# Attention sums of eight blocks added on VectorE instead of GpSimd, and a new order of calls

## The chip, the cores and the metric

The program runs on the 8 cores of one Trainium2 chip: every core runs the same instructions on its own data, and no core waits for another. A core has five engines that run beside each other and meet only at semaphores: TensorE (PE in the profile, with PEld for its weight loads), VectorE (DVE), ScalarE (ACT), GpSimd (POOL) and SyncE (SP), which issues the DMAs. Each engine takes its instructions strictly in the order in which the program lists them. The metric is the device time of the slowest core in microseconds (us); lower is better.

## What is computed

Two layers of a state-space mixer (Mamba-2), a feed-forward block with ternary weights, an attention without a score matrix (an exponentially weighted running sum), and a mixture of 16 small experts, with a layer norm after each. The change touches the third block. Of the reference:

```python
R = (_time_interp(x, EPS_R) @ Wr.T + br)          # K and V in the same way
e = jnp.exp(jnp.clip(W + K, -20.0, 10.0))
past_attention = jnp.cumsum(e * V, axis=1)
past_energy = jnp.cumsum(e, axis=1)
eu = jnp.exp(jnp.clip(U + K, -20.0, 10.0))
A = shift(past_attention) + eu * V                # numerator
B = shift(past_energy) + eu                       # denominator
out = (jax.nn.sigmoid(R) * (A / B)) @ Wo.T + bo
```

`shift` moves by one token. The cumulative sums run over time, separately for each of 1024 features.

## The kernel before, in words

A sequence of 1024 tokens belongs to four cores. Each core computes the mixer and the feed-forward block for the whole sequence (in two tiles of 512 tokens, `t` or `n`, and in chunks of 128, `g` = 0 to 15 over the two layers), and the attention's output and the experts for its own 256 tokens only.

The attention has two halves. Tokens that may lie before the own ones are six chunks `i` of 128: `keys(i, h)` on TensorE, `key_weights` on ScalarE (exp), `clip_weights` on VectorE, and `gather(i, h)` on TensorE, which adds the weighted rows for half `h` of the features; `past()` (VectorE) waits for all twelve gathers, and then `past_sums` (ScalarE) and `past_values` (VectorE) make of them one number a feature, `prev[:, f, 0]` for the numerator; for the denominator it is `twice`. The own 256 tokens go by eight blocks `f_` of 128 features. One block is: `own_block` (TensorE: V, K and R), `own_now` and `own_past` (ScalarE: the two exponentials and a tanh), `clip_own`, `weigh_values` and `scan_own` (VectorE). `w4[f_]` holds four rows of 256 tokens: e*V, e, eu*V, eu; `scan_own` makes the running sums of the first two in `run[f_]`. GpSimd's `join_own` then adds both rows of `run` to rows 2 and 3 of `w4` in one instruction. From here the block goes on as `own_inverse` (ScalarE: ln and exp, one over the denominator with its past), `gate_own` (VectorE), `out_own` (VectorE: adds `prev` to the numerator and multiplies), `att_out` (TensorE, four passes into `p_att`).

TensorE's order also holds `stay_warm`, a 128x128 product that nobody reads, put where the engine would stand idle.

The order of work is written out by hand at the end of each engine's part: a list of some 80 to 260 calls. An instruction that waits holds up all that is behind it on its engine. Besides the attention, the prediction speaks of these calls: on GpSimd `masked(g)`, `decayed(g)` and `fade(g)` (for chunk g: the masked decay matrix `mt`, the scaled inputs `xdec`, the state scaled for the next step `faded`), `add_input(t)` (writes `hx`), `hidden_squares`, `hidden_sum` (`hsq`) and `ffn_input` (`X1`); on ScalarE `age_rows`, `high_rows` (two copies for the keys' decay) and `decays(n)` (exp of the summed decays of tile n, which `decayed` and `fade` of its four chunks need).

Of the kernel before, what the change touches and what calls it, by code (L numbers as in the profile page):

```python
# [20 lines left out]
ALU = mybir.AluOpType  # L21
# [53 lines left out]
def program(nc, d):  # L75
    with ExitStack() as ctx:
# [11 lines left out]
        def sems(names):  # L88
# [154 lines left out]
         prods_ready, run_ready, ab_ready, gate_ready, lden_ready, inv_ready, oatt_ready, att_step,  # L243
         x3_ready) = sems("mixk mixv vt_f vt keys_f ew_raw ew gathered prod_st am prev_st prev xo own_mix k_f r_f kw_f bv eu ev "
                                     "er_raw keep clipped prods run ab gate_o lden inv oatt att_st x3")
# [56 lines left out]
        def _(pool):  # L302
# [124 lines left out]
            diagonal(0)  # L427
# [3 lines left out]
            steps(2)  # L431
            carried_taps(0)
# [5 lines left out]
            gated_wout(0)  # L438
            fade(1)
            masked(2)  # L440
            decayed(2)
            fade(2)
            diagonal(1)
            masked(3)
            fade(3)
            decayed(3)
            steps(4)
            steps(5)
            steps(6)
            masked(4)  # L450
            fade(4)
            decayed(4)
            gated_wout(1)
            decayed(5)
            masked(5)
            fade(5)
            decayed(6)
            fade(6)
            masked(6)
            steps(7)  # L460
            steps(8)
            steps(9)
            fade(7)
            masked(7)
            decayed(7)
            steps(10)
            steps(11)
            masked(8)
            decayed(8)
            decayed(9)  # L470
            masked(9)
            fade(9)
            decayed(10)
            add_input(0)
            fade(10)
            add_input(1)
            masked(10)
            carried_taps(1)
            steps(12)
            masked(11)  # L480
            fade(11)
            decayed(11)
            steps(13)
            steps(14)
            masked(12)
            fade(12)
            decayed(12)
            decayed(13)
            masked(13)
            steps(15)  # L490
            masked(14)
            decayed(14)
            fade(13)
# [4 lines left out]
            ffn_input(0)  # L498
            decayed(15)
            masked(15)  # L500
            fade(15)
            make_late()
            ffn_input(1)
# [3 lines left out]
            join_own(0)  # L507
            join_own(1)
            join_own(2)
            join_own(3)  # L510
            join_own(4)
            join_own(5)
            join_own(6)
            join_own(7)
# [4 lines left out]
        def _(pe):  # L519
# [300 lines left out]
            stay_warm(p_out)  # L820
            project_dt(0)
            project_x(0, 0)
            stay_warm(p_out)
            project_x(0, 2)
            project_x(0, 1)
            differences(0)
            stay_warm(p_out)
# [14 lines left out]
            project_dt(1)  # L842
            project_x(1, 0)
            chunk_back(0)
            chunk_front(1)
            project_x(1, 1)
            project_x(1, 2)
            chunk_front(2)
            chunk_back(1)
            turn_y(0)  # L850
            differences(3)
            project_out(0)
            chunk_front(3)
            chunk_back(2)
            turn_y(1)
            project_z(1, 0)
            project_out(1)
            project_z(1, 1)
            turn_y(2)
            chunk_back(3)  # L860
            project_out(2)
            chunk_front(4)
            differences(4)
            turn_y(3)
            sums(1)
            chunk_front(5)
            project_out(3)
            differences(5)
            chunk_back(4)
            chunk_front(6)  # L870
            differences(6)
            turn_in(2)
            chunk_back(5)
            project_dt(2)
            turn_y(4)
            project_x(2, 0)
            chunk_front(7)
            project_out(4)
            project_x(2, 2)
            turn_y(5)  # L880
            project_x(2, 1)
            differences(7)
            chunk_back(6)
            differences(8)
            sums(2)
            project_out(5)
            differences(9)
            chunk_back(7)
            mean_weight(1)
            turn_y(6)  # L890
            project_z(2, 0)
            chunk_front(8)
            project_out(6)
            project_z(2, 1)
            chunk_front(9)
# [3 lines left out]
            chunk_front(10)  # L899
            differences(10)  # L900
            chunk_back(9)
            turn_in(3)
            differences(11)
            chunk_front(11)
            turn_y(8)
            project_x(3, 0)
            project_out(8)
            project_x(3, 1)
            project_dt(3)
            turn_y(9)  # L910
            chunk_back(10)
            project_x(3, 2)
            project_z(3, 0)
            project_out(9)
            chunk_back(11)
            turn_y(10)
            project_z(3, 1)
            differences(12)
            chunk_front(12)
            project_out(10)  # L920
            sums(3)
            chunk_front(13)
            turn_y(11)
            differences(13)
# [11 lines left out]
            ffn_up(0, 2)  # L936
            project_out(12)
            ffn_down(0, 0)
            ffn_down(0, 1)
            ffn_up(0, 3)  # L940
            chunk_back(14)
            ffn_down(0, 2)
            ffn_sums(0, 0)
            turn_y(13)
            ffn_sums(0, 1)
            ffn_down(0, 3)
            stay_warm(flat4(p_diff), G)
            project_out(13)
            chunk_back(15)
            stay_warm(flat4(p_diff), G)  # L950
            turn_y(14)
            stay_warm(flat4(p_diff), G)
            project_out(14)
            x2_turn(0)
            turn_y(15)
            stay_warm(flat4(p_diff), G)
# [122 lines left out]
        def _(act):  # L1079
# [82 lines left out]
            def tables(name):  # L1162
                act.preload_act_table_set(name + "_and_others")  # L1163
# [1058 lines left out]
```

## Time and profile before

| what | value |
| --- | --- |
| times of the runs shown | 202.59, 222.87, 223.77 us; median 222.87 |
| the profiled execution, whole | 202.42 us |
| its span on the slowest core | 200.6 us (all cores 199.7 to 200.6) |
| busy share of the span | TensorE 94%, weight loads 75%, VectorE 78%, ScalarE 62%, GpSimd 46% |
| instructions | 3832 |

The profile is one execution. The span runs from the first to the last instruction of a core; the whole time is 1.8 us longer. A timeline row gives the start, the busy time, the engine, the line of the program, the operation with what it writes and reads, the number of merged instructions, and in brackets the idle time ahead of it with what ended that. TensorE's share holds the fillers and is no measure of useful work.

### The profile page before, as it was taken

The numbers are of one execution on the slowest core, as the hardware profiler recorded it, in microseconds if no ns is written. First come the engines' busy times: TensorE is split into PE (matmuls) and PEld (weight loads), VectorE is DVE, ScalarE is ACT, GpSimd is POOL, SyncE is SP. The second block draws the span as 40 slices with busy tenths as digits, with TensorE's granted clock in tenths as the row PEclk, the third lists the DMA queues.
The fourth block names the chain that finished last, engine by engine and source line by source line (L and its number), as shares of the span: only waits on it lengthen the run. The fifth ranks groups of instructions, "written<-read, shape, count | busy, mean of one in ns | idle before, by whom it ended". The sixth has DMA issues, their size and how long they took to land.

```text
span 200.6 us, 3832 instructions; the slowest of 8 cores (199.7 to 200.6 us)
## 1 busy us (share of the span) xinstructions
PE 188.5 (94%) x1148; PEld 150.7 (75%) x1148; DVE 155.7 (78%) x445; ACT 124.4 (62%) x300; POOL 92.8 (46%) x128
## 2 busy tenths in 40 slices
PE   7999999999999999899999998999999999797990
PEld 3657877977768977677799875788876889786890
DVE  3298589869699888994899866188759989985983
ACT  2259867963769767777664465664764656954430
POOL 0562568679557449736679806610005552200000
PEclk9999999999999999999999999999999999999998
DMA  4599991000000000000000000000000000000000
GB/s 87 141 259 292 271 329 47 2 3 0 0 5 0 0 0 0 5 2 0 0 3 2 0 5 0 0 0 3 2 0 0 3 0 0 5 0 0 0 3 26
DMA packets 3707, 7.50 MB, mean 37 GB/s; under 512 B 1507, under 2 KB 1763, under 8 KB 3559
## 3 DMA queue, kind: packets, MB, share of 16 engines
q1 hardware_dynamic: 3687, 7.26, 12.6%
q8 instruction: 10, 0.16, 0.3%
q14 instruction: 10, 0.08, 0.1%
HBM read 7.12 MB, written 0.13 MB: 36 GB/s over the span
## 4 chain that ended last, share of the span: by engine, by line
PE 52%; DVE 14%; issue 12%; POOL 8%; ACT 8%; DMA 2%; SPq 1%; DVEq 0%; POOLq 0%; ACTq 0%
PE p_diff L580 5%; PE p_y L610 4%; PE turn L718 3%; PE turn L573 3%; PE turn L557 3%; DMA cst<-in_cst 2%; PE p_out L632 2%; DVE w L1771 2%; PE p_ds L614 2%; PE turn L731 2%; ACT w L1265 2%; DVE acc L1547 2%; PE p_ds L809 2%; PE p_gt L675 2%; POOL X L369 2%
## 5 line engine op out<-in xcount | busy, mean ns | idle before, releaser
L1547 DVE SCALAR_TENSOR_TENSOR acc<-turn,par,acc 128x511 f32<-128x511 f32 (+2 forms) x36 | 26.4, 743 | 2.0 <-ACT acc L1125 1.3
L336 POOL TENSOR_TENSOR mt<-gm,L 128x512 f32<-128x512 f32 x16 | 20.3, 1271 | 15.0 <-DVE gm L1557 11.8
L395 POOL TENSOR_TENSOR w<-run,w 128x512 f32<-128x512 f32 x8 | 10.8, 1356 | 31.6 <-DVE run L1779 31.6
L1163 ACT ACT_TABLE_LOAD x16 | 20.5, 1283 | 0.3
L310 POOL TENSOR_TENSOR st<-a,cst 128x512 f32<-128x512 f32 x16 | 16.5, 1040 | 8.0 <-PE p_diff L580 4.6
L580 PE MATMUL p_diff<-st,cst 128*128 128x512 f32 x32 | 16.7, 603 | 0.2 <-POOL st L310 0.2
L610 PE MATMUL p_y<-xdt,mt 128*128 128x64 f32 x128 | 16.1, 269 | 0.4 <-POOL mt L336 0.4
L610 PEld LDWEIGHTS p_y<-xdt,mt 128*128 128x128 f32 x128 | 15.6, 192 | 0.5 <-issue 0.5
L1138 ACT ACTIVATE L<-p_diff 128x512 f32<-128x512 f32 x16 | 9.5, 591 | 5.6 <-PE p_diff L580 5.5
L345 POOL TENSOR_TENSOR xdec<-xdt,decay 128x256 f32<-128x256 f32 x16 | 10.4, 655 | 4.2 <-DVE btok L1562 4.2
L557 PE MATMUL turn<-u,win 128*128 128x512 f32 x24 | 12.1, 600 | 0.0
L1125 ACT ACTIVATE acc<-turn,par 128x512 f32<-128x512 f32 x12 | 9.3, 775 | 3.3 <-PE turn L557 3.3
L354 POOL TENSOR_TENSOR faded<-state,decay 128x256 f32<-128x256 f32 x14 | 8.7, 624 | 4.9 <-DVE state L1583 4.9
L632 PEld LDWEIGHTS p_out<-wout,yT 128*128 128x128 f32 x64 | 9.0, 191 | 2.2 <-ACT yT L1185 1.8
L605 PEld LDWEIGHTS p_y<-diag,xs 128*128 128x128 f32 x64 | 9.6, 191 | 1.2 <-issue 0.5
L1779 DVE TENSOR_TENSOR_SCAN run<-keep,w 128x514 f32<-128x514 f32 x8 | 10.3, 1288 | 0.2
L614 PE MATMUL p_ds<-xdec,btok 128*128 128x256 f32 x32 | 10.4, 407 | 0.0
L632 PE MATMUL p_out<-wout,yT 128*128 128x128 f32 x64 | 10.0, 279 | 0.2 <-ACT yT L1185 0.2
L731 PEld LDWEIGHTS turn<-vt,ew 128*128 128x128 f32 x72 | 9.3, 192 | 1.0 <-issue 0.7
L718 PE MATMUL turn<-watt,mix_k 128*128 128x512 f32 x18 | 9.4, 602 | 0.6 <-ACT ew L1242 0.6
L605 PE MATMUL p_y<-diag,xs 128*128 128x128 f32 x64 | 9.7, 274 | 0.0
L731 PE MATMUL turn<-vt,ew 128*128 128x129 f32 x72 | 9.6, 275 | 0.0
(291 smaller groups left out, 530.2 us busy)
## 6 DMA issues: line engine op xcount, KB each, us to landing
watt<-in_watt SPq DMA_DIRECT2D x1, 1536.0 KB
win<-in_win SPq DMA_DIRECT2D x2, 322.0 KB, 5.2
x<-in_x SPq DMA_DIRECT2D x2, 256.0 KB, 4.5
wvn<-in_wvn SPq DMA_DIRECT2D x1, 512.0 KB
wo<-in_wo SPq DMA_DIRECT2D x1, 512.0 KB
gproj<-in_gproj SPq DMA_DIRECT2D x1, 512.0 KB
uproj<-in_uproj SPq DMA_DIRECT2D x1, 512.0 KB
dproj<-in_dproj SPq DMA_DIRECT2D x1, 512.0 KB
```

Source lines behind the costliest of these rows:

```text
L310: v.tensor_tensor(st[g % 2][:, :, :], a[n % 2][:, c, :].unsqueeze(2).broadcast_to([P, NH, Q]), tri.unsqueeze(1).broadcast_to([P, NH, Q]), ...
L336: v.tensor_tensor(mt[g % 2][:, :, :], gm[g % 2][:, :].unsqueeze(1).broadcast_to([P, NH, Q]), L[g % 2][:, :, :], ALU.mult).then_inc(mt_read ...
L557: mm(turns[XBANK[i]][:, :], win[:, n // NT, lo:lo + P], u[:, :], start=True, stop=True).then_inc(x_full[i], 1)
L580: mm(p_diff[:, :, :], low, st[g % 2][:, :, :], start=True, stop=True).then_inc(diff_full, 1)
L605: mm(p_y[:, 0, 2 * i:2 * i + 2, :], xs[k][:, i, q], diag[:, n // NT, i, :], start=first(g) and i == 0, stop=False, skip_group_check=True)
L610: last = mm(p_y[:, 0, h, :], mt[b][:, h, :], xdt[b][:, h, :], start=False, stop=True, skip_group_check=True)
L614: mm(p_ds, btok[b][:, :], xdec[b][:, :, :], start=True, stop=True).then_inc(ds_full, 1)
L632: last = mm(p_o, yT[g % 2][:, i, :], wout[:, g // NK, i, :], start=(i == 0), stop=(i == 1))
L718: mm(p_keys[i][h], mix_k[:, k], watt[:, 0, n], start=True, stop=False)
L731: last = mm(m_at(f_), ew[i % 2][:, f_ * P:(f_ + 1) * P], vt[:, i, :], start=(i == 0 and f_ % FPB == 0), stop=(i == NPREV - 1), skip_group_ ...
L1163: act.preload_act_table_set(name + "_and_others")
L1547: v.scalar_tensor_tensor(acc[:, j, late:], turns[XBANK[i]][:, 0:TT - late], par[:, l, w:w + 1], acc[:, j, late:], ALU.mult, ALU.add).then_ ...
```

## The change

GpSimd's `join_own` is gone. VectorE gets two smaller functions in its place: `join_own`, which adds the running sum of the denominator (row 3), and `join_values`, which adds the running sum and `prev` to the numerator (row 2). `out_own` becomes a plain product. A new semaphore, `num_ready`, takes the place of `prev_ready` in front of it. The lists of calls of all four computing engines are written in a new order; the calls are otherwise the same (263 on TensorE before and after, with 56 fillers in each).

```diff
-            def join_own(f_):
-
-                pool.wait_ge(run_ready, f_ + 1)
-                v.tensor_tensor(w4[f_][:, 2:, 1:], run[f_][:, :, 0:OWN], w4[f_][:, 2:, 1:], ALU.add).then_inc(ab_ready, 1)
...
+            def join_own(f_):
+
+                dve.wait_ge(run_ready, f_ + 1)
+                v.tensor_tensor(w4[f_][:, 3, 1:], run[f_][:, 1, 0:OWN], w4[f_][:, 3, 1:], ALU.add).then_inc(ab_ready, 1)
+
+            def join_values(f_):
+
+                dve.wait_ge(prev_ready, 1)
+                dve.wait_ge(run_ready, f_ + 1)
+                v.scalar_tensor_tensor(w4[f_][:, 2, 1:], run[f_][:, 0, 0:OWN], prev[:, f_, 0:1], w4[f_][:, 2, 1:], ALU.add, ALU.add)\
+                    .then_inc(num_ready, 1)
...
             def out_own(f_):
 
-                dve.wait_ge(prev_ready, 1)
+                dve.wait_ge(num_ready, f_ + 1)
                 dve.wait_ge(gate_ready, f_ + 1)
-                v.scalar_tensor_tensor(w4[f_][:, 2, 1:], w4[f_][:, 2, 1:], prev[:, f_, 0:1], w4[f_][:, 3, 1:], ALU.add, ALU.mult)\
+                v.tensor_tensor(w4[f_][:, 2, 1:], w4[f_][:, 2, 1:], w4[f_][:, 3, 1:], ALU.mult)\
                     .then_inc(oatt_ready, 1)
```

Of the new order three places matter here. The first is VectorE, from the arrival of the past sums to the last own block. L1757 (L1744 after) is `past_values`, L1786 (L1785) `gate_own`, L1792 (L1791) `out_own`; before:

```order
L1771 SCALAR_TENSOR_TENSOR w<-p_out,bve,w 128x2x256
L1779 SCALAR_TENSOR_TENSOR run<-keep,w 128x514
L1757 TENSOR_TENSOR prev<-am,bvs 128x8
L1786 SCALAR_TENSOR_TENSOR w<-er,w 128x256 x2
L1792 SCALAR_TENSOR_TENSOR w<-w,prev 128x256 x2
L1786 SCALAR_TENSOR_TENSOR w<-er,w 128x256 x2
L1792 SCALAR_TENSOR_TENSOR w<-w,prev 128x256
```

And after the change, where L1772 is the new `join_own` and L1778 `join_values`:

```order
L1772 TENSOR_TENSOR w<-run,w 128x256
L1744 TENSOR_TENSOR prev<-am,bvs 128x8
L1772 TENSOR_TENSOR w<-run,w 128x256
L1778 SCALAR_TENSOR_TENSOR w<-run,prev,w 128x256
L1785 SCALAR_TENSOR_TENSOR w<-er,w 128x256
L1778 SCALAR_TENSOR_TENSOR w<-run,prev,w 128x256
L1785 SCALAR_TENSOR_TENSOR w<-er,w 128x256
L1778 SCALAR_TENSOR_TENSOR w<-run,prev,w 128x256
L1785 SCALAR_TENSOR_TENSOR w<-er,w 128x256
L1791 TENSOR_TENSOR w<-w 128x256 x3
```

All eight `join_values` and the last two `join_own` stand in this stretch; the other six `join_own` stand earlier, between the scans. `scan_own(6)` and `weigh_values(7)` now come ahead of `past()`.

The second place is GpSimd from the last step matrix (`st`) to the last chunk of the second layer; before:

```order
L310 TENSOR_TENSOR st<-a,cst 128x512
L336 TENSOR_TENSOR mt<-gm,L 128x512
L345 TENSOR_TENSOR xdec<-xdt,decay 128x256
L354 TENSOR_TENSOR faded<-state,decay 128x256 x2
L376 TENSOR_TENSOR hsq<-hid 128x512 x2
L380 TENSOR_TENSOR hsq<-hsq 128x512
L369 TENSOR_SCALAR X<-s,fmv,frs 128x128 x4
L345 TENSOR_TENSOR xdec<-xdt,decay 128x256
L336 TENSOR_TENSOR mt<-gm,L 128x512
L354 TENSOR_TENSOR faded<-state,decay 128x256
```

And after:

```order
L345 TENSOR_TENSOR xdec<-xdt,decay 128x256 x2
L354 TENSOR_TENSOR faded<-state,decay 128x256
L336 TENSOR_TENSOR mt<-gm,L 128x512 x2
L345 TENSOR_TENSOR xdec<-xdt,decay 128x256
L362 TENSOR_TENSOR hx<-h,x 128x512
L354 TENSOR_TENSOR faded<-state,decay 128x256 x2
L376 TENSOR_TENSOR hsq<-hid 128x512 x2
L380 TENSOR_TENSOR hsq<-hsq 128x512
L369 TENSOR_SCALAR X<-s,fmv,frs 128x128 x4
L354 TENSOR_TENSOR faded<-state,decay 128x256
L345 TENSOR_TENSOR xdec<-xdt,decay 128x256
L336 TENSOR_TENSOR mt<-gm,L 128x512
```

`add_input(1)` (L362) has come in ahead of `fade(13)` and `fade(14)`, and `fade(15)` has moved from behind the last `decayed` and `masked` to ahead of both.

The third place is ScalarE around `decays(3)` (`decay`), before:

```order
L1138 ACTIVATE L<-p_diff 128x512
L1185 ACTIVATE yT<-p_out 128x256
L1133 ACTIVATE decay<-turn 128x48
L1178 ACTIVATE junk,ss<-yg 128x256
L1092 ACTIVATE lss<-ss,eps 128x1
L1094 ACTIVATE r<-lss 128x1
```

And after:

```order
L1165 ACTIVATE junk,ss<-yg 128x256
L1079 ACTIVATE lss<-ss,eps 128x1
L1081 ACTIVATE r<-lss 128x1
L1172 ACTIVATE yT<-p_out 128x256
L1160 ACTIVATE ages_r<-ew 66x1024
L1120 ACTIVATE decay<-turn 128x48
L1125 ACTIVATE L<-p_diff 128x512
L1156 ACTIVATE dkr<-ew 66x1024
```

`decays(3)` now stands behind the squares and root of chunk 11 and behind `age_rows` (`ages_r`), which came some 40 instructions later before.

## Rows read from the trace of the kernel before

**Rows 1.** The page's head: the span of the slowest core.

```profile
span 200.6 us, 3832 instructions; the slowest of 8 cores (199.7 to 200.6 us)
```

**Rows 2.** Busy time by stretch: bounds, length, each engine's busy us, clock.

```profile
15.00:68.80 53.80, 53.44 (x335) 42.93 (x333) 44.86 (x125) 40.17 (x95) 35.33 (x46) 1.00 0.29 89
68.80:126.20 57.40, 54.89 (x344) 43.68 (x343) 47.48 (x145) 37.05 (x94) 37.01 (x53) 1.00 0.01 1
147.70:168.50 20.80, 20.66 (x118) 16.79 (x117) 19.77 (x28) 11.96 (x25) 8.33 (x7) 1.00 0.00 1
```

**Rows 3.** Timeline of VectorE, the own blocks (start, busy, line, operation).

```profile
147.69 0.43 DVE L1763 TENSOR_SCALAR w<-w 128x512 f32<-128x512 f32 x1 [3.46 <-ACT w L1253]
148.94 1.23 DVE L1779 TENSOR_TENSOR_SCAN run<-keep,w 128x514 f32<-128x514 f32 x1
...
150.52 0.75 DVE L1771 SCALAR_TENSOR_TENSOR w<-p_out,bve,w 128x512 f32<-128x512 f32 x1
151.19 0.71 DVE L1722 TENSOR_SCALAR ew<-ew 128x512 f32<-128x512 f32 x1
...
154.18 1.40 DVE L1779 TENSOR_TENSOR_SCAN run<-keep,w 128x514 f32<-128x514 f32 x1
```

**Rows 4.** The page's groups: GpSimd's joins.

```profile
L395 POOL TENSOR_TENSOR w<-run,w 128x512 f32<-128x512 f32 x8 | 10.8, 1356 | 31.6 <-DVE run L1779 31.6
```

**Rows 5.** Timeline of VectorE from `past()` to the last block.

```profile
168.53 0.55 DVE L1748 TENSOR_TENSOR prod<-turn,wvn 128x384 f32<-128x384 f32 x1
...
176.02 0.41 DVE L1786 SCALAR_TENSOR_TENSOR w<-er,w 128x256 f32<-128x256 f32 x1
176.36 0.48 DVE L1792 SCALAR_TENSOR_TENSOR w<-w,prev 128x256 f32<-128x256 f32 x1
176.75 0.41 DVE L1786 SCALAR_TENSOR_TENSOR w<-er,w 128x256 f32<-128x256 f32 x1
...
178.71 0.88 DVE L1792 SCALAR_TENSOR_TENSOR w<-w,prev 128x256 f32<-128x256 f32 x2
```

**Rows 6.** Timeline of ScalarE: the first and the last of 16 inverse instructions.

```profile
171.47 0.49 ACT L1265 ACTIVATE w<-w,twice 128x256 f32<-128x256 f32 x1
...
177.92 0.42 ACT L1267 ACTIVATE w<-w 128x256 f32<-128x256 f32 x1
```

**Rows 7.** Timeline of TensorE: the first own block, the fillers, the first `att_out`.

```profile
144.01 0.63 PE L745 MATMUL p_y<-own_mix,watt 128*128 128x256 f32 x2
...
167.98 3.96 PE L776 MATMUL turn<-cst 128*128 128x128 f32 x34
...
174.69 1.16 PE L768 MATMUL p_ds<-wo,w 128*128 128x128 f32 x8 [1.19 <-DVE w L1792]
```

**Rows 8.** Timeline of GpSimd, the last chunks of the second layer.

```profile
99.47 1.27 POOL L336 TENSOR_TENSOR mt<-gm,L 128x512 f32<-128x512 f32 x1 [1.75 <-DVE gm L1557]
...
103.35 0.61 POOL L354 TENSOR_TENSOR faded<-state,decay 128x256 f32<-128x256 f32 x1 [1.29 <-DVE state L1583]
...
108.80 3.63 POOL L369 TENSOR_SCALAR X<-s,fmv,frs 128x128 f32<-128x128 f32 x4
...
114.20 0.60 POOL L354 TENSOR_TENSOR faded<-state,decay 128x256 f32<-128x256 f32 x1
```

**Rows 9.** The chain that ended last: chunk 15's product behind GpSimd's work.

```profile
114.38 1.08 PE p_y L610 x8
```

**Rows 10.** Timeline of ScalarE: `decays(3)`, `age_rows`, and the third gelu of tile 1.

```profile
93.30 0.21 ACT L1133 ACTIVATE decay<-turn 128x48 f32<-128x48 f32 x1
...
116.70 1.04 ACT L1173 ACTIVATE ages_r<-ew 66x1024 fp32r<-66x1024 f32 x1
...
129.52 0.60 ACT L1209 ACTIVATE hid<-p_y 128x512 f32<-128x512 f32 x1 [0.94 <-PE p_y L666]
```

**Rows 11.** Core 7: TensorE's last products, then the clock (behind the busy time).

```profile
194.24 0.83 PE L809 MATMUL p_ds<-dproj,gu 128*128 128x128 f32 x6
...
197.00:198.00 1.00, 0.00 (x0) 0.71 0.00 0
```

More of the change, by code:

```diff
@@ L437, in _ @@
             decayed(1)
-            gated_wout(0)
+            diagonal(1)
             fade(1)
-            masked(2)
             decayed(2)
             fade(2)
-            diagonal(1)
+            masked(2)
+            decayed(3)
+            fade(3)
             masked(3)
-            fade(3)
-            decayed(3)
             steps(4)
@@ L498, in _ @@
             ffn_input(0)
+            fade(15)
             decayed(15)
             masked(15)
-            fade(15)
             make_late()
-            ffn_input(1)
             hidden_squares(1, 0)
@@ L506, in _ @@
             hidden_sum(1)
[L507 to L514, printed above, removed]
+            ffn_input(1)
             fade(0)
@@ L1039, in _ @@
             att_out(0)
+            stay_warm(turns[1])
             att_out(1)
+            stay_warm(turns[1])
+            att_out(2)
+            att_out(3)
             stay_warm(turns[1])
@@ L1044, in _ @@
             stay_warm(turns[1])
-            stay_warm(turns[1])
-            att_out(2)
-            att_out(3)
             att_out(4)
@@ L1380, in _ @@
             gated_rstd(9)
+            between(11)
             tables("silu")
+            silu_x1(3)
             leave(3, 2)
+            squares(10)
             silu_z(3, 0)
[L1384 to L1385 removed]
+            silu_z(3, 1)
             silu_bc(3)
+            silu_x0(3)
+            tables("natural_log_exp")
             take_y(10)
[L1388 to L1390 removed]
+            between(12)
             gated_rstd(10)
[L1392 to L1394 removed]
             squares(11)
             gated_rstd(11)
+            take_y(11)
+            age_rows()
+            decays(3)
             between(13)
+            high_rows()
             ffn_scales(0)
             between(14)
+            between(15)
             squares(12)
[L1401 to L1402 removed]
             ffn_high(0)
@@ L1963, in _ @@
             convolution(1, 1, 1)
+            chunk_back(0)
             chunk_front(2)
@@ L2005, in _ @@
             residual(6)
-            thresholds(2)
-            ternary(0)
-            chunk_front(9)
             chunk_back(8)
             residual(7)
+            chunk_front(9)
             stats(3)
+            thresholds(2)
             normed(3)
+            ternary(0)
+            chunk_back(9)
             chunk_front(10)
-            chunk_back(9)
-            chunk_front(11)
             residual(8)
@@ L2029, in _ @@
             convolution(3, 2, 2)
+            ternary(1)
             chunk_back(11)
```

395 lines of the change are left out of this document (199 added, 196 removed).

## The prediction

> **What bounds the kernel now.** I read the page's head first: the slowest core's span is 200.6 us [rows 1], the profiled execution took 202.42 us in all, so 1.8 us lie around the span, and I keep them. Of the three runs shown one took 202.59 us, like the profiled execution, and two took 223 us, which makes the median 222.87; the sum below is made against 202.42 and is meant for executions like that one.
>
> Then the busy times by stretch [rows 2]. From 15.0 to 68.8 us TensorE is busy for 53.44 of 53.80 us: a new order can give back at most 0.4 us there. From 68.8 to 126.2 us it is busy for 54.89 of 57.40, so 2.5 us of idle are there to be won, and the chain of waits runs over other engines. From 147.7 to 168.5 us VectorE is busy for 19.77 of 20.80 and TensorE for 20.66: the own blocks fill both. The reader is to see that GpSimd, which the change relieves, is busy for 8.33 us there and limits nothing, while VectorE, which gets the work, has one us left.
>
> The timelines give the order of the end. VectorE starts the own blocks at 147.69, after 3.46 us of idle [rows 3], and `past()` at 168.53 [rows 5]; TensorE's last gather is over just after 168.0, where its fillers begin [rows 7]. ScalarE begins the inverses at 171.47 and ends them at 177.92 + 0.42 = 178.34, which is 6.87 us for eight or 0.86 a block [rows 6]. VectorE follows with a gate and an output for each block and ends at 178.71 + 0.88 = 179.59 [rows 5]. From there to the end, 21.0 us, nothing is moved that matters.
>
> **The change, part by part.** (a) *Up to `past()`.* From 147.69 to 168.53 VectorE takes 20.84 us. It now has six `join_own` more there. No row shows an add of two 128x256 operands in SBUF on VectorE; the nearest are the gate (0.34 from start to start, 176.02 to 176.36) and the output, which also reads a scalar per feature (0.39, 176.36 to 176.75) [rows 5]. I take 0.34 for an add without such a scalar and 0.39 with one; 0.48, the longest busy time, is the bound above. Six by 0.34 is 2.0 us. `weigh_values(7)` now comes ahead of `past()`, 0.67 us (150.52 to 151.19), and `clip_weights(3, 0)` goes into the 3.46 us of idle, some 0.4 us [rows 3]. GpSimd's joins no longer get in the way: a scan took 1.23 us alone and 1.40 beside a join (three like that, 0.5 us), a clip of past weights 0.71 us, 0.3 more than the 0.43 of a clip of the same size (a second such stretch, 0.6 us together) [rows 3]. That is 2.0 + 0.7 - 0.4 - 1.1 = +1.2 us. Against it, clip, weigh and scan of one block now stand less often right behind each other; 0.1 us for each of eight is my estimate, -0.8. On the other side `past()` waits for the gathers. TensorE has the same products between the first own block (144.01) and the last gather, but now turns x2 ahead of two gathers and so comes to the first own block some 0.5 us later (estimate). Both sides then meet at +0.3; bounds 0 and +1.2.
>
> At this place a rule can be weighed against the rows. Scan and join overlapped, and the scan lost 0.17 us [rows 3]; a join takes 1.36 us [rows 4]. The Trainium skill, SBUF — State Buffer, section "Who interferes with whom", says that VectorE and GpSimd share a pair of ports and that whichever comes second is blocked for the other's whole instruction. By the rows the removal returns 1.1 us; by the rule, with every join in VectorE's way, it would return up to 8 x 1.36 = 10.9.
>
> (b) *From the past sums to the last output.* A block costs VectorE a gate and an output now, 0.34 + 0.39 = 0.73 us, less than ScalarE's 0.86, so VectorE waits for ScalarE. After the change it is `join_values` 0.39, gate 0.34 and a plain product 0.34, 1.07 us: VectorE sets the pace, and 8 x (1.07 - 0.86) = 1.7 us are added. Some 0.5 us come back, since the first `join_values` and the last `join_own` run while the first inverse is awaited: +1.2. With 0.34 for all adds it is +0.8, with 0.48 for the new ones +1.9. `att_out` waits for it, then all the rest.
>
> (c) *`decays(3)` on ScalarE.* It ran at 93.30; now the squares and the root of chunk 11 and `age_rows`, 1.04 us [rows 10], stand ahead of it: some 1.8 us later (estimate). Queued behind it on GpSimd are `decayed` and `fade` of chunk 12 and with them `masked(13)` and `masked(14)`. GpSimd had 1.75 us of idle before `masked(14)` and 1.29 before `fade(14)` [rows 8]. The latter is filled by `add_input(1)`, an add of the size of `mt`, 1.27 us; the former takes most of the 1.8. I put what is left at `fade(14)` at +0.75; bounds 0 and 1.8.
>
> (d) *`fade(15)`*, 0.60 us [rows 8], now stands ahead of `decayed(15)` and `masked(15)`, and chunk 15's product in the chain waits for that mask [rows 9]: +0.6 with nothing to cover it. All GpSimd work from `fade(14)` to there is back to back (3.63 us of X1 alone).
>
> (e) *Second feed-forward tile.* The third gelu waited 0.94 us for TensorE [rows 10], because a down projection stood ahead of that up projection; now it stands behind. The fourth then waits behind `values_turn(0)`. I take -0.4; bounds -0.9 and 0. `ffn_input(1)` goes behind `hidden_sum(1)`; it is 3.6 us like its twin [rows 8] and is needed only behind the root of the hidden sums, so I cost it at nothing; uncovered it would be the whole 3.6.
>
> (f) *All else in the mixer* (convolutions, projections, the ternary weights moved elsewhere): the same instructions, 0; bounds -2.0, most of the idle of rows 2, and +2.0, the same amount newly opened.
>
> Sum: 0.3 + 1.2 + 0.75 + 0.6 - 0.4 + 0 = +2.45, so 202.42 + 2.45 = 204.9 us, 1.2% slower. A measurement of this kernel tells about 2% (4 us) from no change; this is within it.
>
> **Rivals.** *Slower by TensorE's clock.* Between the fillers and the first `att_out` TensorE stands idle for 1.19 us now [rows 7], and the clock stays at its full level, 2.4 GHz. On core 7 the last product ended at 194.24 + 0.83 = 195.07, and the mean of 0.71 in the stretch from 197 puts the fall to 0.50 (1.2 GHz) at 197.4, 2.35 us later [rows 11]. After the change one filler of 20 is gone (3.96 / 17 = 0.23 us [rows 7]) and three `join_values` stand ahead of the first output, so the gap is about 1.7 us if gathers and `past()` meet as now. But `scan_own(6)` and `weigh_values(7)` have come ahead of `past()`: if they make it start 0.7 us or more after the last gather, the gap reaches 2.35. At half clock an `att_out` takes about 0.9 us for 0.45 and its six fillers 2.7 us, 9.9 in all, against 6.5 in which VectorE delivers: up to 3.4 us. Time 204.9 + 2.7 = 207.6. The Trainium skill, TensorE: Matmul & The Clock Gate, Part 1, says the same: throttled is the default, and activity releases it.
>
> *Slower by the mixer.* Both `project_z(2, .)` now stand ahead of `chunk_front(8)`, and `ternary(0)` ahead of `chunk_back(9)` on VectorE. If each stalls TensorE by an us or two, (f) is at its bound: 206.9.
>
> *No change.* (c) finds more idle than I count and the mixer gives back a little: 0.3 + 1.2 + 0.6 - 0.9 - 0.5 = +0.7, 203.1.
>
> *Faster.* The new order wins nearly all idle of 68.8 to 126.2 and the joins held VectorE more than I see: 202.4 - 4.5 = 197.9. Rows 2 allow 2.9 us at most, so it needs both. By the rule on ports alone: 204.9 + 1.1 - 10.9 = 195.1; the rows speak against it, 3 in 100.
>
> **How the numbers follow.** The forecast 0.52, no change 0.22, the clock 0.10, the mixer 0.10, faster 0.06 with the rule's share in it. Of the forecast's own spread 0.03 lies beyond 206.5, which is 2% over 202.42. So: faster by over 2% 0.06, within 2% 0.52 + 0.22 - 0.03 = 0.71, slower by over 2% 0.10 + 0.10 + 0.03 = 0.23. The range 201.0 to 207.5 leaves out the 0.06 that is faster and about half of the two slow rivals, 0.10 to 0.12.
>
> **What would show it.** (a) `past()` about as late after the first clip as now, the scans at 1.23 us throughout. (b) VectorE without idle between past sums and last output, 1.07 us a block, and the last output 12.3 us after `past()` instead of 11.06. (c) `decays(3)` near 95 us, `fade(14)` near 104. (d) 0.6 us between X1 and the last `xdec`. (e) a gelu wait below 0.5 us. The prediction is wrong if the new adds run far from 0.34 to 0.39 us, if `past()` moves by over 1.2 us, or if the first 95 us differ by more than 2.

## The result: 225.06 us, and the profile after

| | before | after |
| --- | --- | --- |
| executions | 202.59, 222.87, 223.77, 202.64, 223.45 us | 224.86, 225.48, 224.92, 225.12, 225.06 us |
| median | 222.87 us | 225.06 us |
| ratio given | | 1.1115, interval 1.1055 to 1.1175 |
| span of the slowest core in the profile | 200.6 us | 222.9 us |

The prediction, 204.9 us within 201.0 to 207.5, is wrong. The ratio sets executions in which some cores had a reduced TensorE clock, the only ones that the changed kernel had, against those of before in which none had; both kernels have executions of about 223 us, and what follows is about how often, and why.

The view of the cores of the changed kernel says it at once (span, mean granted clock):

```profile
core 0: 204.1 us, clock 0.983
core 1: 203.0 us, clock 0.998
core 2: 222.9 us, clock 0.861
core 3: 222.2 us, clock 0.858
core 4: 222.9 us, clock 0.862
core 5: 221.1 us, clock 0.863
core 6: 222.0 us, clock 0.864
core 7: 221.4 us, clock 0.864
```

Cores 0 and 1 run the same instructions as the others, at full clock, in 203 to 204 us. On the other three pairs of cores the clock is lower from 14 us on. The view by stretches of core 2 (bounds, length, then the busy us of TensorE, weight loads, VectorE, ScalarE and GpSimd, the granted clock, DMA share, GB/s):

```profile
10.00:14.00 4.00, 4.00 (x13) 2.08 (x14) 3.40 (x14) 3.22 (x9) 2.19 (x3) 1.00 1.06 235
14.00:20.00 6.00, 6.00 (x28) 4.43 (x27) 5.96 (x13) 4.58 (x10) 4.15 (x10) 0.82 0.95 301
100.00:110.00 10.00, 10.00 (x59) 8.38 (x59) 6.71 (x26) 7.47 (x20) 5.30 (x6) 0.81 0.00 0
160.00:172.00 12.00, 12.00 (x54) 9.27 (x53) 6.94 (x15) 4.75 (x12) 0.00 (x0) 0.81 0.00 1
174.00:180.00 6.00, 6.00 (x30) 4.40 (x29) 5.76 (x11) 4.30 (x12) 0.00 (x0) 1.00 0.00 0
```

TensorE was busy throughout (4.00 of 4.00 us from 10 us on) when the clock fell at 14 us to 0.81, which is neither of its two levels of 2.4 and 1.2 GHz, and it was as busy (6.00 of 6.00) behind the rise. On all six cores it fell between 13.9 and 14.5 us and rose between 172.5 and 173.5. Between them TensorE paces the kernel, and the span grows by some 19 us (medians of 222.8 and 204.0 over all runs of this kernel). The Trainium skill, TensorE: Matmul & The Clock Gate, Part 1, names a peak-current limit that takes the clock to 13/16, 1.95 GHz. The level agrees, 13/16 being 0.8125; the Trainium skill has it fall on a whole die and last as long as the load does, and here it fell on pairs of cores (cores 2 and 3 without 0 and 1 of their die) and ended under load.

Core 1, at full clock, is the one to set against the rows of before. The attention on its VectorE (start, busy time, line, operation, count, idle time ahead):

```profile
149.35 0.43 DVE L1750 TENSOR_SCALAR w<-w 128x512 f32<-128x512 f32 x1 [0.48 <-ACT w L1240]
...
151.70 2.34 DVE L1766 TENSOR_TENSOR_SCAN run<-keep,w 128x514 f32<-128x514 f32 x2
153.96 0.40 DVE L1772 TENSOR_TENSOR w<-run,w 128x256 f32<-128x256 f32 x1
154.28 0.42 DVE L1750 TENSOR_SCALAR w<-w 128x512 f32<-128x512 f32 x1
...
169.57 0.54 DVE L1735 TENSOR_TENSOR prod<-turn,wvn 128x384 f32<-128x384 f32 x1
...
173.17 0.48 DVE L1778 SCALAR_TENSOR_TENSOR w<-run,prev,w 128x256 f32<-128x256 f32 x1
173.56 0.41 DVE L1785 SCALAR_TENSOR_TENSOR w<-er,w 128x256 f32<-128x256 f32 x1
173.90 0.48 DVE L1778 SCALAR_TENSOR_TENSOR w<-run,prev,w 128x256 f32<-128x256 f32 x1
...
181.19 0.75 DVE L1791 TENSOR_TENSOR w<-w 128x256 f32<-128x256 f32 x2
```

And its TensorE: the last chunk's product, the first own block, and the first `att_out`, which answer to [rows 9] and [rows 7]; then ScalarE's `decays(3)` and the third and fourth gelu of the second tile, which answer to [rows 10]; last GpSimd's X1, `fade(15)` and last mask, which answer to [rows 8]:

```profile
115.12 1.07 PE L597 MATMUL p_y<-xdt,mt 128*128 128x64 f32 x8 [0.58 <-POOL mt L336]
...
145.95 0.38 PE L732 MATMUL p_y<-own_mix,watt 128*128 128x256 f32 x1
...
175.99 0.71 PE L755 MATMUL p_ds<-wo,w 128*128 128x128 f32 x4 [1.40 <-DVE w L1791]
```

```profile
94.34 0.20 ACT L1120 ACTIVATE decay<-turn 128x48 f32<-128x48 f32 x1
...
129.37 0.60 ACT L1196 ACTIVATE hid<-p_y 128x512 f32<-128x512 f32 x1 [0.47 <-PE p_y L653]
131.06 0.60 ACT L1196 ACTIVATE hid<-p_out 128x512 f32<-128x512 f32 x1 [1.09 <-PE p_out L653]
```

```profile
108.45 4.16 POOL L369 TENSOR_SCALAR X<-s,fmv,frs 128x128 f32<-128x128 f32 x4
112.58 0.61 POOL L354 TENSOR_TENSOR faded<-state,decay 128x256 f32<-128x256 f32 x1
...
113.72 1.26 POOL L336 TENSOR_TENSOR mt<-gm,L 128x512 f32<-128x512 f32 x1
```

Core 1 and the core of the rows of before start `differences(0)`, TensorE's product `p_diff<-st`, at the same time (13.15 and 13.14 us), so times can be compared directly. Its span is 203.0 - 200.6 = 2.4 us longer: at full clock the sum of +2.45 came out, though not by its terms (below).

### The profile page after: what moved, and what is told of

Read it like the earlier page. It is cut to its first block, busy times and chain, and to the rows that moved or that the text cites. A ratio compares the mean times of both kernels' runs of the same rounds, so it can differ in the third digit from the quotient of the medians.

```text
span 222.9 us, 3848 instructions; the slowest of 8 cores (203.0 to 222.9 us)
## 1 busy us (share of the span) xinstructions
PE 210.5 (94%) x1148; PEld 171.1 (77%) x1148; DVE 158.7 (71%) x461; ACT 123.8 (56%) x300; POOL 82.4 (37%) x120
## 4 chain that ended last, share of the span: by engine, by line
PE 80%; DVE 9%; issue 3%; ACT 3%; DMA 3%; SPq 1%; DVEq 0%; ACTq 0%
PE p_diff L567 8%; PE p_y L597 7%; PE turn L544 6%; PE p_ds L601 4%; PE p_out L619 4%; PE p_y L592 4%; PE turn L560 4%; PE turn L705 4%; PE p_y L590 3%; DMA win<-in_win 3%; PE turn L718 2%; DVE run L1766 2%; PE turn L662 2%; PE p_gt L662 2%; PE p_diff L763 2%
## 5 line engine op out<-in xcount | busy, mean ns | idle before, releaser
L567 PE MATMUL p_diff<-st,cst 128*128 128x512 f32 x32 | 19.6, 699 | 0.0
L597 PE MATMUL p_y<-xdt,mt 128*128 128x64 f32 x128 | 18.9, 299 | 0.0
L597 PEld LDWEIGHTS p_y<-xdt,mt 128*128 128x128 f32 x128 | 18.6, 224 | 0.0
L619 PEld LDWEIGHTS p_out<-wout,yT 128*128 128x128 f32 x64 | 10.6, 222 | 4.4 <-ACT yT L1172 2.2
L601 PE MATMUL p_ds<-xdec,btok 128*128 128x256 f32 x32 | 12.3, 471 | 0.0
L592 PEld LDWEIGHTS p_y<-diag,xs 128*128 128x128 f32 x64 | 11.3, 224 | 1.1
L705 PE MATMUL turn<-watt,mix_k 128*128 128x512 f32 x18 | 11.3, 718 | 0.8 <-ACT ew L1229 0.8
L592 PE MATMUL p_y<-diag,xs 128*128 128x128 f32 x64 | 11.3, 308 | 0.0
L1172 ACT ACTIVATE yT<-p_out 128x256 f32<-128x256 f32 x16 | 6.1, 378 | 8.8 <-PE p_out L610 8.8
L1229 ACT ACTIVATE ew<-turn 128x512 f32<-128x512 f32 x9 | 5.4, 595 | 9.2 <-PE turn L706 9.2
```

The source lines that it names most:

```text
L567: mm(p_diff[:, :, :], low, st[g % 2][:, :, :], start=True, stop=True).then_inc(diff_full, 1)
L592: mm(p_y[:, 0, 2 * i:2 * i + 2, :], xs[k][:, i, q], diag[:, n // NT, i, :], start=first(g) and i == 0, stop=False, skip_group_check=True)
L597: last = mm(p_y[:, 0, h, :], mt[b][:, h, :], xdt[b][:, h, :], start=False, stop=True, skip_group_check=True)
L601: mm(p_ds, btok[b][:, :], xdec[b][:, :, :], start=True, stop=True).then_inc(ds_full, 1)
L619: last = mm(p_o, yT[g % 2][:, i, :], wout[:, g // NK, i, :], start=(i == 0), stop=(i == 1))
L705: mm(p_keys[i][h], mix_k[:, k], watt[:, 0, n], start=True, stop=False)
```

## The experiments

A pair counts as fallen when the mean clock of its cores is under 0.95; fallen cores lie at 0.81 to 0.94, the others at 0.96 and above. The runs under one heading shared a chip; chips differ, so each run is read beside the kernel before on its chip.

**First chip: does the fall come by chance, and with which half of the change?**

> The changed kernel unaltered, to see how often and on which cores its TensorE clock falls to 0.81 at 14 us. Theory A (the fall is drawn anew in each execution, with the same odds for both kernels): some of the executions have all eight cores near 1.0 and take 204 to 206 us; cores at full clock have spans of 203 to 205 us. Theory B (the changed order of the first 14 us brings the fall): every execution has cores at 0.86 on the mean and takes 224 to 226 us.

> The kernel before, unaltered, listed core by core. Theory A: executions of 202.5 us and of 223 us as for the changed kernel, in the same proportion; in the long ones pairs of cores at 0.86, with spans of 220 to 222 us. Theory B: at least two of five executions at 202.5 us, where the changed kernel has none.

e3 keeps the order of before and moves the adds; only the gates and outputs behind `past_values` stand as in the change:

```diff
             scan_own(0)
             clip_own(1)
+            join_own(0)
             weigh_values(1)
...
             past()
             weigh_values(7)
             scan_own(7)
             past_values()
-            gate_own(0)
-            gate_own(1)
+            join_own(7)
+            join_values(0)
+            gate_own(0)
+            join_values(1)
+            gate_own(1)
```

> The order of before, with VectorE's two adds for a block in place of GpSimd's join. The first 140 us are those of before. By the terms (a) and (b) of the prediction 202.4 + 0.3 + 1.2 = 203.9 us where the clock stays full. Theory A: executions at 204 and at 225 us. Theory B: executions at 204 us as often as before has them at 202.5, since the first 14 us are those of before.

e4 is the changed kernel with GpSimd's `join_own` and the old `out_own`; the calls of the two adds leave VectorE's list:

```diff
             ffn_input(1)
+            join_own(0)
...
+            join_own(7)
             fade(0)
```

> The new order with GpSimd's join and the old output, no add on VectorE. By the terms (c), (d) and (e) of the prediction 202.4 + 0.75 + 0.6 - 0.4 = 203.4 us where the clock stays full. Theory A: executions at 203.4 and at 224 us. Theory B: every execution at 223 to 225 us, as the first 14 us are those of the changed kernel.

| run | pairs fallen | executions | span of cores at full clock, median |
| --- | --- | --- | --- |
| before, beside e1 to e4 | 10 of 68 | 202.19 to 203.75 (10), 222.35 to 223.4 (7) | 200.2 |
| e2, before once more | 14 of 56 | 202.12 to 203.18 (5), 222.34 to 228.92 (9) | 200.2 |
| e1, the changed kernel | 20 of 24 | 225.25 to 226.43 (6) | 203.9 |
| e3, arithmetic only | 10 of 32 | 205.28 to 208.65 (3), 224.99 to 226.78 (5) | 202.3 |
| e4, order only | 17 of 24 | 227.66 to 229.03 (6) | 206.1 |

Which pairs fall changes from execution to execution, but the odds are not the same: both theories had a part. The new order has 7 to 8 in 10 (the changed kernel 35 of 44 with its first five executions, 15 of 20), the old order 1.5 to 3 in 10, whichever engine adds. With four pairs, one is nearly always among the fallen, and the slowest core sets the time. By the cores at full clock, with the 1.8 us around the span, e3 takes 204.1 us, near the 203.9 expected, and e4 207.9, not 203.4: GpSimd's joins cost more in the new order than in the old (see the rivals below).

**Second chip: the first 16 us.** e5 puts the calls of before in front of the changed kernel's lists, e6 does the reverse. From TensorE and VectorE (GpSimd and ScalarE likewise):

```diff
             stay_warm(p_out)
+            stay_warm(p_out)
             project_dt(0)
+            project_x(0, 0)
             stay_warm(p_out)
             project_x(0, 2)
-            project_x(0, 0)
             project_x(0, 1)
...
             softplus_in(0)
-            softplus_out(0)
             stats(1)
+            softplus_out(0)
+            convolution(0, 0, 0)
+            convolution(0, 0, 1)
             convolution(0, 2, 0)
```

> The changed kernel, but the calls of the first 16 us stand in the order of before on all four engines. Theory S (what the engines do ahead of 14 us sets the odds of the fall to 0.81): it falls on about 2 in 10 pairs of cores as in the kernel before, where the changed kernel had 35 of 44, and some executions keep the full clock on all cores and take 205 to 206 us. Theory R (the odds belong to the rest of the program, through what the execution before it left): about 8 in 10 pairs, every execution at 224 to 226 us.

> The kernel before, but the calls of the first 16 us stand in the new order. Theory S: the clock falls on about 8 in 10 pairs and nearly every execution takes 222 to 224 us. Theory R: about 2 in 10 pairs as in the kernel before, and half of the executions at 202 to 203 us.

e7 and e8 take fillers out of the changed kernel: the five between `differences(0)` and `differences(1)`, and all eleven ahead of `differences(2)`.

```diff
             differences(0)
-            stay_warm(p_out)
...
-            stay_warm(p_out)
             differences(1)
```

> The changed kernel without the five fillers between the first two products of p_diff, about 1.1 us of TensorE's work just ahead of the fall. If the odds hang on how full TensorE is there, clearly under 8 in 10 pairs fall, and executions of 204 to 206 us appear. If they hang on the other engines or on the transfers, 8 in 10 and 225 us remain. TensorE waits there for GpSimd, so the span at full clock stays at 204 us.

> The changed kernel without the eleven fillers ahead of the third product of p_diff. If TensorE's work ahead of 14 us sets the odds, still fewer pairs fall than without five. The price may be a late rise from half clock at the start: one core at half clock from 8.1 to 15.0 us in the run of the order alone had a span 3.7 us longer than its neighbour; so 204 to 209 us where the clock does not fall later, and 225 us where it does.

| run | pairs fallen | executions | span of cores at full clock, median |
| --- | --- | --- | --- |
| before | 11 of 44 | 203.48 to 205.8 (3), 222.31 to 223.58 (8) | 200.2 |
| e5, new with the old start | 5 of 28 | 206.93, 206.96, 224.74 to 225.52 (5) | 204.1 |
| e6, old with the new start | 26 of 32 | 223.06 to 224.18 (8) | 201.0 |
| e7, no mid fillers | 21 of 24 | 224.78 to 226.0 (6) | 204.1 |
| e8, no early fillers | 0 of 24 | 208.63 to 210.6 (6) | 205.4 |

The odds go with the start: the first 16 us carry them from one kernel to the other, both ways. Core 3 of both kernels, stretch 8 to 14 us and the two us behind it, first after, then before (columns as above):

```profile
8.00:14.00 6.00, 5.98 (x28) 3.88 (x29) 4.22 (x16) 3.83 (x11) 2.82 (x3) 1.00 0.82 238
14.00:16.00 2.00, 2.00 (x12) 1.45 (x11) 2.00 (x4) 0.84 (x3) 2.00 (x5) 0.85 1.02 283
```

```profile
8.00:14.00 6.00, 5.83 (x29) 3.61 (x28) 3.66 (x15) 2.90 (x8) 4.53 (x9) 1.00 0.61 167
14.00:16.00 2.00, 2.00 (x12) 1.34 (x11) 1.93 (x4) 1.67 (x5) 1.12 (x2) 1.00 1.09 331
```

On this core TensorE is busy for 0.15 us more, VectorE for 0.56, ScalarE for 0.93, GpSimd for 1.71 less. But this core also started `differences(0)` 1.09 us earlier (12.05 against 13.14 us). Over all eight cores of both profiles only ScalarE (3.22 to 3.90 us after, 2.71 to 2.90 before) and GpSimd (2.04 to 2.89 after, 2.85 to 4.53 before) differ; VectorE (3.13 to 4.29 and 3.66 to 4.54) and the share of the transfers (0.60 to 0.88 and 0.60 to 0.89) overlap, and TensorE has 5.83 us in both on the mean (from 10 to 14 us alone 3.98 to 4.00 after and 3.83 before, on every core).

The five fillers of e7, just ahead of the fall, are not needed for it: without them TensorE was busy for 5.54 us from 8 to 14 us and 3.68 us from 10 to 14 us on the mean of the cores, less than before the change, at full clock, and 21 of 24 pairs fell. So TensorE's load there does not set the odds alone. ScalarE's goes with them in these runs (means of 2.7 to 2.8 us in before, e3 and e5; 3.4 to 3.7 in the changed kernel, e4, e6 and e7), but e15 below breaks the row with 2.84 us; a cause is not shown by it.

Without all eleven nothing fell. In e8 seven of eight cores ran at half clock around 10 to 14 us, at least one in each pair. The Trainium skill, TensorE: Matmul & The Clock Gate, Part 1, calls throttled the default, which activity releases; the trace agrees as far as the half clock came where the fillers were gone. Core 3, then core 7, which kept its clock:

```profile
10.00:13.00 3.00, 2.88 (x5) 1.25 (x6) 2.32 (x13) 1.28 (x4) 1.66 (x2) 0.66 0.98 216
```

```profile
10.00:13.00 3.00, 2.86 (x7) 0.95 (x5) 2.93 (x13) 2.62 (x7) 2.04 (x2) 1.00 1.01 264
```

The half clock and the waits that the fillers had covered cost 1.3 us of span (205.4 against 204.1 of e5 and e7), far less than the 19 us of a fall.

**Third chip: fillers or the other engines, and the kernel before with a lighter start.**

```diff
             stay_warm(p_out)
+            stay_warm(p_out)
             project_dt(0)
-            stay_warm(p_out)
             project_x(0, 2)
+            stay_warm(p_out)
             project_x(0, 0)
             project_x(0, 1)
             differences(0)
-            stay_warm(p_out)
```

This is e9; e10 is e5 with the fillers in the new places. e11 and e12 are the kernel before without all eleven, and without the first five:

```diff
             turn_in(0)
-            stay_warm(p_out)
...
-            stay_warm(p_out)
             project_dt(0)
```

> The changed kernel; only the eleven early fillers of TensorE stand where before has them (five, one behind the first projection, four), all else in the new order. If the places of the fillers set the odds of the fall to 0.81, about 2 in 10 pairs of cores fall. If the odds hang on VectorE, ScalarE and GpSimd working 1.3 us earlier beside TensorE, about 8 in 10 pairs fall and nearly all executions take 225 us.

> The complement: the start of before on all engines (as in e5), but TensorE's fillers where the change has them (four, one ahead of the first projection, five). Fillers as the cause: about 8 in 10 pairs fall. The other engines as the cause: about 2 in 10, as the 5 of 28 of e5.

> The kernel before without the eleven fillers ahead of the third product of p_diff. As in e8 no pair falls to 0.81 (0 of 24 there); a core may run at half clock between 10 and 15 us and lose up to 3.5 us. All executions then take 203 to 208 us, where half of those of before take 222 us. If e8 owes its steady clock to the rest of the new order, some pairs fall and executions of 222 us remain.

> The kernel before without the five fillers between the first turns and the first projection, the other six kept. If the odds follow the amount of work of TensorE in the first 10 us, fewer pairs fall than the 2 in 10 of before, and the half clock lasts shorter than in e11: executions of 202 to 205 us, seldom 222. If only all eleven together matter, the odds stay at 2 in 10.

| run | pairs fallen | executions | ratio to before, interval |
| --- | --- | --- | --- |
| before | 2 of 68 | 202.29 to 204.34 (16), 220.45 | |
| e9 | 2 of 24 | 206.62 to 207.24 (5), 215.74 | 1.0178, 1.0144 to 1.0212 |
| e10 | 0 of 24 | 207.09 to 207.55 (6) | 1.0194, 1.0163 to 1.0224 |
| e11 | 0 of 48 | 203.27 to 205.47 (12) | 1.0083, 1.0056 to 1.0109 |
| e12 | 0 of 24 | 204.64 to 206.98 (6) | 1.0143, 1.0096 to 1.0189 |

On this chip the clock hardly ever falls, so e9 and e10 do not tell their two theories apart, and the 0 of e11 and e12 say little. They tell what the rest of the change costs where no pair falls: 1.8 to 1.9%, 207.1 and 207.3 us in the median.

**Fourth and fifth chip.** e13 is the changed kernel again, e14 is e9 and e15 is e10; e16 leaves two of the first five fillers in the kernel before; e17 is e11 and e18 is e12.

> The changed kernel beside e14 and e15 on one chip. On the chip of e9 and e10 the clock of before fell on 2 of 68 pairs, so their 0 of 24 each says nothing yet. If this chip is like that one, the changed kernel falls on few pairs too, and its executions at full clock take 206.5 to 207.5 us against 202.6 to 203.4 of before; if the new start brings the fall on every chip, 8 in 10 pairs fall.

> As e9, the new order with the early fillers of TensorE where before has them. Beside e13: fillers as the cause, at most 3 in 10 pairs fall where e13 has 8 in 10. The other engines as the cause, as many as in e13.

> As e10, the old start with the new places of the fillers. Fillers as the cause: as many pairs fall as in e13. The other engines as the cause: at most 3 in 10.

> The kernel before with two of its five first fillers. If the odds follow TensorE's work in the first 10 us step by step, fewer pairs fall than in the kernel before on the same chip, and fewer cores go to half clock at the start than the 2 of 8 of e12: executions of 202 to 205 us. If two are too few to hold the clock, some cores lose 1 to 3 us, as in e12.

> The kernel of e11 (before without the eleven early fillers) on another chip, to see whether it keeps its clock where that of before falls. If the fillers are what fills TensorE up to the fall, 0 of all pairs fall again, all executions take 203 to 206 us, and on a chip where the clock of before falls on 1 or 2 in 10 pairs it beats both kernels in the median by 7 to 8%. If e11 owed it to its chip, as many pairs fall as in before, and 222 us appear.

> The kernel of e12 (before without the first five fillers) beside it. If the odds follow the amount of TensorE's work in the first 10 us, they lie between those of e17 and of e16 (5 of 48 on a chip with 10 of 68 for before), with executions of 202 to 207 us and now and then 222. If the five alone decide, none falls.

| run | pairs fallen | executions, median |
| --- | --- | --- |
| before, fourth chip | 10 of 68 | 222.51 |
| e13, the changed kernel | 19 of 32 | 225.22 |
| e14, old places of the fillers | 12 of 24 | 225.49 |
| e15, old start, new places of the fillers | 15 of 32 | 225.42 |
| e16, before with two of five | 5 of 48 | 205.28 |
| before, fifth chip | 17 of 44 | 223.37 |
| e17, before without eleven | 1 of 24 | 205.92 |
| e18, before without five | 1 of 24 | 205.44 |

Neither theory of e14 and e15 holds alone: with either half of the new start, half of the pairs fall, against 6 in 10 with both (8 in 10 were expected of e13) and 1.5 in 10 in the kernel before. So either half is enough to raise the odds; that the two together raise them further, these counts are too few to show. Which quantity brings the fall (the load of all engines together, the transfers beside it, when things meet) stays open. e17 and e18 show that the lighter start keeps the clock on a chip where the kernel before loses it on 17 of 44 pairs: medians of 205.9 and 205.4 us against 223.4 of before, 8% less; the changed kernel did not run on that chip and has 225 on others. On the third chip, where the clock of before hardly falls, e11 is 0.8% and e12 1.4% slower than before. e16 cannot be told from before in its odds (5 of 48 against 10 of 68).

What keeps the clock in e8, e17 and e18 is not settled either. In their profiles seven, six and five of the eight cores ran at half clock between 10 and 14 us, at least one in each pair; in that of e16, whose odds are not shown to be lower, one core did; in that of e7, where 21 of 24 pairs fell, none. As pairs with a core at half clock also kept their clock in e4 and e6, with all fillers in place (last section), the half clock itself may be what spares a pair, and not the load that is missing. No run parts the two.

## Why the prediction was wrong

**The step that failed.** Part (f) put all else in the mixer at 0 ("the same instructions, 0"), with bounds of 2.0 us, and the first part read from TensorE's busy 53.44 of 53.80 us that a new order can change little there. Both took the clock of that stretch as given. Its start was reordered too, and that raised the odds of the fall from 64 of 348 pairs (all executions of before with clocks by core) to 54 of 76; on the two chips that ran both kernels, from 34 of 192 to 39 of 56. A fall costs some 19 us, far outside the bounds of (f). Before it lay the choice to make the sum "against 202.42" and for "executions like that one", when two of the three times shown were 223 us: that the kernel has two kinds of executions was in view, and that a change could move the share of each was not asked. None of the rivals held it; the rival on the clock looked at the attention's tail, 160 us too late.

**The sum, at full clock.** On core 1, against the rows of before:

| step | predicted | measured |
| --- | --- | --- |
| (c) and (d), to the end of chunk 15's product | +0.75 + 0.6 | 115.12 + 1.07 = 116.19 against 115.46 [rows 9]: +0.73 |
| (e) to the end of the fourth gelu | -0.4 | 131.66 against 130.60: +1.06 in all, so +0.33 |
| (f) from there to the first clip of an own block | 0 | 149.35 against 147.69 [rows 3]: +1.66 in all, so +0.60 |
| (a) to `past()` | +0.3 | 20.22 instead of 20.84 us: -0.62 |
| (b) to the last output | +1.2 | 181.94 - 169.57 = 12.37 against 11.06 [rows 5]: +1.31 |
| rest | 0 | +0.07 |

They add up to +2.42 for a forecast +2.45, by luck: the errors of the terms cancel.

(a) came out under its lower bound of 0. `join_own` costs 0.32 to 0.34 us from start to start, as taken from the gate's row. What the removed joins give back was undersized: e3, in the old order, needs 21.26 us from the first clip to `past()` (147.28 to 168.54 on core 1) with seven adds more (2.3 us), so the joins had cost some 20.84 + 2.3 - 21.26 = 1.9 us and not 1.1. The other 1.04 us came from the new order: it has one product more there and one add and one clip less, about the same work, and none of the 0.90 us that VectorE waits in e3 ahead of its last clip of past weights. `scan_own(6)` stood ahead of `past()` before the change too; only `weigh_values(7)` came ahead, as the sum had it.

(b) is right in its parts: `join_values` 0.39 us from start to start (173.17 to 173.56), the gate 0.34, VectorE without idle time, 12.37 us for a forecast 12.3.

(c) and (d) together cost half of the forecast, at the place that it named: chunk 15's product, which waited 0.58 us for its mask. But (c) did not come out. `decays(3)` came 1.04 us later (94.34 against 93.30 [rows 10]) and not 1.8, `fade(14)` 0.37 (103.72 against 103.35 [rows 8]) and not 0.75, and X1 began 0.35 us earlier than before (108.45 against 108.80), as the squares and sums ahead of it took 0.7 us less. (d) did: from the end of X1 to the last `xdec` `fade(15)` takes 0.57 us. The rest is X1 itself, 4.16 us instead of 3.63, which was not forecast.

(e) has the wrong sign. The third gelu waited 0.47 us instead of 0.94, as forecast, but the fourth now waits 1.09 us, behind a down projection and `values_turn(0)`; in the kernel before it followed at once:

```profile
130.01 0.59 ACT L1209 ACTIVATE hid<-p_out 128x512 f32<-128x512 f32 x1
```

That the fourth would wait was seen, and priced by half of the third's gain; the sums of the hidden squares and the last down projection hang on the fourth.

(f) held a further loss of 0.60 us between that gelu and the first own block, inside its bounds.

**The rivals.** The gap of TensorE before `att_out(0)` was 1.40 us (about 1.7 in the forecast), and the clock held there. In e3 it was 2.00 us, less than the 2.35 of the rival; on its core 0 the clock then fell, at no cost to its span (202.4 us like core 1, which had the same gap and kept it). TensorE on core 0, and the clock:

```profile
175.41 1.82 PE L755 MATMUL p_ds<-wo,w 128*128 128x128 f32 x8 [2.00 <-DVE w L1791]
```

```profile
176.00:178.00 2.00, 2.00 (x11) 2.00 (x11) 2.00 (x7) 1.92 (x5) 0.00 (x0) 0.50 0.00 0
```

The rule on the ports was given 3 in 100 as a cause of a gain, by taking every join to stand in VectorE's way for its whole length. e4, with the joins in the new order, shows which of VectorE's instructions it touches. VectorE and GpSimd, core 1 of e4:

```profile
151.40 2.34 DVE L1779 TENSOR_TENSOR_SCAN run<-keep,w 128x514 f32<-128x514 f32 x2
153.87 1.21 DVE L1763 TENSOR_SCALAR w<-w 128x512 f32<-128x512 f32 x1
155.12 0.75 DVE L1771 SCALAR_TENSOR_TENSOR w<-p_y,bve,w 128x512 f32<-128x512 f32 x1
...
159.46 3.18 DVE L1722 TENSOR_SCALAR ew<-ew 128x512 f32<-128x512 f32 x3
...
175.36 1.27 DVE L1757 TENSOR_TENSOR prev<-am,bvs 128x8 f32<-128x8 f32 x1
```

```profile
152.70 3.51 POOL L395 TENSOR_TENSOR w<-run,w 128x512 f32<-128x512 f32 x2 [16.66 <-DVE run L1779]
...
158.50 3.51 POOL L395 TENSOR_TENSOR w<-run,w 128x512 f32<-128x512 f32 x2 [2.29 <-DVE run L1779]
...
175.33 1.27 POOL L395 TENSOR_TENSOR w<-run,w 128x512 f32<-128x512 f32 x1 [2.24 <-DVE run L1779]
```

An add of 128x8 that takes 0.16 us on core 1 after the change lasts 1.27 us, as long as the join beside it; a clip 1.21 instead of 0.42; the product that reads PSUM is not held up (0.75 us). With a scan it goes by which starts first. Here a join starts beside the second scan of a pair: the scans keep their time (2.34 us for two, as without joins), and the join takes 2.10 us instead of 1.27. In the kernel before, scans that start while a join runs take 1.40 us instead of 1.23 [rows 3]. The Trainium skill, SBUF — State Buffer, "Who interferes with whom", says that whoever issues first gets the shared ports and the other waits for the whole instruction, and that an instruction of VectorE with at most one input in SBUF, outside its two-port modes, does not contend. The clip, the add and the product agree with it; join and scan, where they came second, lost less than the time beside each other (0.83 of 1.04 us, 0.17 of 0.31). From the first clip to `past()` e4 takes 172.31 - 149.04 = 23.27 us without an add, the changed kernel 20.22 with six: in the new order the joins on GpSimd cost VectorE 3.05 + 2.0 = 5 us. So the new order needs the move to VectorE; in the old one (e3) the move costs 2.1 us of span at full clock (202.3 against 200.2).

**Where no pair falls.** e5 had 206.93 and 206.96 us and e10 207.3 in the median, not 204.9: within the range, but again beside the sum. Core 0 of the changed kernel shows why: at 112 and 136 us its clock was at 0.50 (1.2 GHz) for some 3.4 us each.

```profile
112.00:113.00 1.00, 1.00 (x7) 1.00 (x7) 0.93 (x5) 0.84 (x4) 1.00 (x3) 0.52 0.00 0
113.00:115.00 2.00, 2.00 (x10) 1.82 (x9) 1.97 (x12) 0.20 (x1) 0.98 (x1) 0.50 0.00 0
...
136.00:139.00 3.00, 3.00 (x9) 1.88 (x9) 2.33 (x13) 0.90 (x3) 0.17 (x1) 0.50 0.00 0
```

Ahead of each TensorE did products with one column (`p_y<-cst,hsq` and the like, 128x1) with a wait of 0.33 and 0.38 us between them. Core 0 started `differences(0)` 1.00 us earlier than core 1 (12.15 against 13.15) and ended 1.1 us later, so the two falls cost 2.1 us. In the profiles of e5, e9 and e10 the cores with both are at 204.2 to 205.2 us, those with neither at 202.5 to 203.1, and each profile has cores of the first kind, which set the time. No core of the profile of before fell there, and TensorE does not wait between those products. But core 1 of the changed kernel has the same two waits (0.33 and 0.39 us) and kept its clock, so the waits alone do not decide it; that they bring it was not tried.

## What to carry to other kernels

Where a kernel's times come in two groups, read the clock by core first, and forecast what a change does to the share of each group: the order of the first 16 us decided some 20 us here, with TensorE busy for 5.83 of the 6 us from 8 to 14 us in both orders. Fillers that keep TensorE busy at the start are not free; a start with fewer of them cost about 1 us of a core's span and kept 46 of 48 pairs of cores from falling (e17, e18), where the kernel before kept 27 of 44. Before moving an elementwise operation between GpSimd and VectorE, look at which of VectorE's instructions run beside it: here clips and adds in SBUF waited for a join, products that read PSUM did not, and of a scan and a join the one that started later lost time.

## What the runs showed of the hardware

- A third level of TensorE's clock, 0.81, that falls on both cores of a pair (0 and 1, 2 and 3, and so on) and not on the die, at 14 us, and ends at 173 us under full load. In two executions of e15 and two of the kernel before (one of them in e2), four or two cores had 0.81 to 0.82 as the mean of the whole span, and 225 to 230 us.
- The odds of it differ by chip: the kernel before had 2 of 68 pairs on one, 17 of 44 on another.
- With one core of a pair at half clock ahead of 14 us the pair kept its clock in both profiles of the new start that show one: core 2 of e6, and core 5 of e4:

```profile
8.00:14.00 6.00, 5.93 (x24) 5.37 (x25) 1.03 (x7) 1.21 (x3) 0.19 (x1) 0.52 0.30 84
```
